# Row-maximum scores on the two 64-row halves of the array, and the second layer's weights loaded and split in earlier stages

## The chip, the cores and the metric

The kernel runs on one core of one Trainium2 chip. The metric is the device time of one execution in microseconds (us), lower is better. The engines are named as the profile names them: PE is TensorE (PEld its weight loads), DVE is VectorE, ACT is ScalarE, POOL is GpSimd, SP is SyncE, which here issues nearly all DMAs.

## The reference

Two layers over x, 16 x 512 rows of 256. What is computed, cut to what matters here:

```
xn = layernorm(x)
# layer 0: a fast-weight block whose result does not need the states here,
# and a mixture of 16 experts, two per row
x  = x + L0_attn(xn) + (xn + routed(xn) + shared(xn))
# layer 1
xn = layernorm(x)
h  = rms_norm(xn) * (gamma + 1)
qkv = h @ w_qkv                       # 256 x 3072, 16 heads of 64
sim = (q * 64**-0.5) @ k.T            # 512 x 512 per head and batch
attn = softmax(sim)                   # exp(sim - rowmax) / sum
out = (attn @ v) reshaped @ w_out     # 1024 x 256
x  = x + out + (xn @ ternary(weight) * alpha + bias)
```

Products with more precision than one fp32r pass are made from two halves of each number: `hi` is the rounded number, `lo` the rest, and a product is hi x hi + hi x lo + lo x hi (`three`).

## The kernel before, in words

Four stages follow each other, each in its own block that ends with all engines joined.

`route` (0 to about 355 us) normalises the rows, makes the queries of layer 0 and its hidden products (`hidden`, L632: pairs of matmuls on array rows 0 to 63 and 64 to 127), picks two experts per row and scatters rows to `rows_dram` (POOL). Beside it the experts' weights are loaded in 16 pieces (`raw`, SP), ACT makes their `hi` half (L419) and DVE the `lo` half (L542, `weights_low`); all 16 `lo` pieces stand at the end of DVE's order, 4 and 4 in the last step and 8 behind it.

`experts` (to about 508 us) runs over 72 pairs of row tiles: load, turn, multiply with the expert's weights, add the bias, store. `settle` (to about 692 us) gathers two results per row (POOL), adds them, normalises, turns rows to `xT_dram` and makes the base term. Its loop has 16 windows `w` of two units; SP also loads a first 512 KB piece of w_qkv into `outs` and gamma.

`phase_b` (to the end) is the attention, written out by hand as a software pipeline of one step `g` per head, 256 heads. Its prologue loads the rest of w_qkv and w_out in pieces (SP), ACT makes `hi` (L1369, L1371), DVE `lo` (L1469, L1474), and the first steps wait for them. In each step PE runs, in this order: `scores_t(g,0)` (L1635, L1636: 4 matmuls, transposed scores with the row maximum subtracted, feeding exp), `scores(g+1,0)` (L1621: 2 matmuls of 128 rows x 512 columns into the two banks of `psN`, read by DVE's maximum L1498), `weigh(g-1,1)` (6 matmuls into `psV`), `scores_t(g,1)`, `scores(g+1,1)`, then in even steps `kq` for the queries of heads g+2 and g+3 (6 matmuls into `psX`) and in odd steps a unit of values or output (`shared`), `weigh(g,0)`, the turn of the maxima (L1705), and the other of `shared` and `kq` for keys.

The query pair goes through several engines. ACT copies `psX` to `qA` rows 0 to 63 (L1405, one per head), DVE writes the rest `q_lo` to `qA` rows 64 to 127 (L1487), SP copies `qA`'s upper rows to `qB` (L1285). `kA` holds k_hi twice (rows 0 to 63, and a copy by SP, L1280, in rows 64 to 127), so one matmul of 128 rows gives k_hi x (q_hi + q_lo). On ACT and SP the order within an even step is fixed by the code: ACT does exp, high part, exp, then the two copies out of `psV` (L1425 the sums' row into `inverse`, L1426 `outs`), then the two of `qA`; SP does the kA copy, `spread_sums` (L1266, which waits for L1425), then the qB copy. Every engine takes its instructions in order.

Of the kernel before, what the change touches and what calls it, by code (L numbers as in the profile page):

```python
# [73 lines left out]
class Early:  # L74

    def __init__(self, nc, ctx):
        self.xT = [ctx.enter_context(nc.sbuf_tensor(f"xT_{p}", [P, KD, S], F32R)) for p in ("hi", "lo")]
        self.outs = ctx.enter_context(nc.sbuf_tensor("outs", [P, 2, S], F32))  # L80
        self.gamma1 = ctx.enter_context(nc.sbuf_tensor("gamma1", [P, KD], F32))
        self.xt_in, self.k_in, self.gamma_in = [ctx.enter_context(nc.semaphore(n)) for n in ("xt_in", "k_in", "gamma_in")]
# [38 lines left out]

def need(eng, sem, per, n, k):

    if per * n + k > 0 and n >= 0:
        eng.wait_ge(sem, per * n + k)


def route(nc, io, rows, part, region, jobs, kept, ahead, raw, wr_hi, bias_bc, raw_in):
# [3 lines left out]
    XR, XN, XT = 3, 5, 8  # L132
    spare = rows.shape[0] - NE * region
    with ExitStack() as ctx:
# [6 lines left out]
        def bank(name, n=1):  # L141
# [66 lines left out]
        small_in = [sem(f"small_in{i}") for i in range(8)]  # L208
# [5 lines left out]
         rt_dve, rt_act, c_pe, tb_dve, tb_in, br_in, ends_in) = map(sem, (  # L214
             "const_in", "const_pool", "const_dve", "w1_act", "wr_act", "wr_dve", "tern_dve", "tern_pe", "ln_dve", "ln_pool",
             "ln_act", "t_pe", "t_act", "r_pe", "r_act", "r_dve", "z_pool", "zs_dve", "zq_dve", "q_pe", "q_act",
             "g_pe", "g_act", "g_dve", "b_pe", "b_act", "rt_dve", "rt_act", "c_pe", "tb_dve", "tb_in", "br_in",
# [19 lines left out]
        def _(sp):  # L237
# [25 lines left out]
            for v in steps:  # L263
                u = v - 2
                if v == 17:
                    sp.wait_ge(tern_dve, 11)
                    sp.dma_start(bias_bc[:], io["br"].rearrange("e n -> (e n)").partition_broadcast(P)).then_inc(br_in, 16)
                if v == NU - 1:
# [8 lines left out]
                    for k in range(2):  # L277
                        sp.dma_start(kept.table[0:1, k * 2 * P:(k + 1) * 2 * P].rearrange("a (p h) -> a p h", p=P),
                                     jobs_u[:, k]).then_inc(tb_in, 16)
# [5 lines left out]
                if v >= 0 and v < 16:  # L285
                    k, q = v // 8, v % 8
                    cols = slice(q * NE * D // 8, (q + 1) * NE * D // 8)
                    sp.dma_start(raw[:, k, cols], io["wr_t"][k * P:(k + 1) * P, cols]).then_inc(raw_in, 16)
            for r in range(XN):
                sp.wait_ge(sent[r], 16 * TOP * TB * len(range(r, GN, XN)))  # L290
            sp.wait_ge(ends_in, 16 * (NE + spare // P))
            sp.wait_ge(tb_in, 32)
            sp.wait_ge(br_in, 16)
# [62 lines left out]
        def _(a):  # L356
# [10 lines left out]
            for v in steps:  # L367
# [48 lines left out]
                if 4 <= v < 20:  # L416
                    at = weights_of_experts(v - 4)
                    a.wait_ge(raw_in, 16 * (v - 3))
                    a.activation(wr_hi[at], raw[at], ACT.Copy).then_inc(wr_act, 1)  # L419

        @block.vector
        def _(v_):
# [115 lines left out]
            def weights_low(first, end):  # L538
                for c in range(first, end):
                    at = weights_of_experts(c)  # L540
                    v.wait_ge(wr_act, c + 1)
                    v.tensor_tensor(raw[at].bitcast(F32R), raw[at], wr_hi[at].bitcast(F32), ALU.subtract).then_inc(wr_dve, 1)  # L542

            for s in steps:
                f1, f3, f4 = s + 1, s + 3, s + 4
                if s == NU - 1:
                    make_tables()
                    weights_low(0, 4)
# [27 lines left out]
                if s == NU - 1:  # L576
                    weights_low(4, 8)
# [38 lines left out]
            weights_low(8, 16)  # L616
# [94 lines left out]
def experts(nc, io, rows, results, region, jobs, kept, ahead, raw, wr_hi, bias_bc, raw_in):  # L711
    with ExitStack() as ctx:  # L712
# [10 lines left out]
        wr = [wr_hi, raw[:].bitcast(F32R)]  # L723
# [45 lines left out]
        def _(sp):  # L769
# [10 lines left out]
            for n in range(PAIRS):  # L780
# [3 lines left out]
                sp.dma_start(out_dram[n], ys[:, n % 4]).then_inc(y_out[n % 4], 16)  # L784
                if n >= PAIRS - 5 and n < PAIRS - 2:
# [76 lines left out]
def settle(nc, io, results, part, xT_dram, base_dram, early, kept, ahead):  # L862
# [4 lines left out]
    with ExitStack() as ctx:  # L867
# [6 lines left out]
        def bank(name, n=1):  # L874
# [5 lines left out]
        x1 = sb("x1", [P, XR, U, D])  # L880
# [15 lines left out]
        (const_pool, s_dve, v_dve, f_dve, s_act, p_pe, x_act, t_pe, t_act, f_pe, o_dve) = map(sem, (  # L896
            "const_pool", "s_dve", "v_dve", "f_dve", "s_act", "p_pe", "x_act", "t_pe", "t_act", "f_pe", "o_dve"))
# [13 lines left out]
        def _(sp):  # L911
# [10 lines left out]

            for u in range(3, AR):
                load(u)
            for u in range(NU):
# [7 lines left out]
                if u == 3:  # L933
                    for k in range(KD):
# [848 lines left out]
```

## Time and profile before

| what | value |
|---|---|
| median of 3 runs | 2931.93 us (2929.26 to 2936.22) |
| the profiled execution's own time | 2933.54 us |
| its span | 2931.8 us |
| PE busy in the span | 2763.0 us (94%) |
| DVE, ACT, POOL busy | 2102.1, 1857.1, 1969.5 us |
| PE's share of the chain that ended last | 72% |
| mean granted TensorE clock | 0.979 |

The table is of the page's head, its busy times and its chain. A matmul's own length in the trace holds its way through the array as well, and successive matmuls overlap, so what one costs in a stream is read from the distance between starts.

### The profile page before, as it was taken

The numbers are of one execution on the slowest core, as the hardware profiler recorded it, in microseconds if no ns is written. First come the engines' busy times: TensorE is split into PE (matmuls) and PEld (weight loads), VectorE is DVE, ScalarE is ACT, GpSimd is POOL, SyncE is SP. The second block draws the span as 40 slices with busy tenths as digits, with TensorE's granted clock in tenths as the row PEclk, the third lists the DMA queues.
The fourth block names the chain that finished last, engine by engine and source line by source line (L and its number), as shares of the span: only waits on it lengthen the run. The fifth ranks groups of instructions, "written<-read, shape, count | busy, mean of one in ns | idle before, by whom it ended". The sixth has DMA issues, their size and how long they took to land.

```text
span 2931.8 us, 46455 instructions
## 1 busy us (share of the span) xinstructions
PE 2763.0 (94%) x13570; PEld 2044.7 (70%) x13570; DVE 2102.1 (72%) x3548; ACT 1857.1 (63%) x2682; POOL 1969.5 (67%) x1177
## 2 busy tenths in 40 slices
PE   6889798785999999999999999999999999999997
PEld 4555498674677777777777777777777777777775
DVE  6878776786677777777777777777777777777774
ACT  4555332234677777777777777777777777777774
POOL 4667610771676777777777777777777777777775
PEclk8999999898999999999999999999999999999998
DMA  4442388894222222322221222222222222132221
GB/s 132 142 144 97 133 264 266 273 309 152 51 51 56 65 63 48 72 44 65 50 68 43 72 52 59 54 65 63 47 73 44 65 50 68 43 72 52 60 56 43
DMA packets 251933, 266.18 MB, mean 91 GB/s; under 512 B 96064, under 2 KB 196672, under 8 KB 251712
## 3 DMA queue, kind: packets, MB, share of 16 engines
q1 hardware_dynamic: 239552, 231.47, 29.8%
q0 software_dynamic: 12288, 33.57, 3.6%
q8 instruction: 46, 0.75, 0.1%
q14 instruction: 47, 0.39, 0.0%
HBM read 123.37 MB, written 73.92 MB: 67 GB/s over the span
## 4 chain that ended last, share of the span: by engine, by line
PE 72%; ACT 1%; DVE 1%; POOL 1%; DMA 1%; issue 0%; SPq 0%; POOLq 0%; ACTq 0%; DVEq 0%
PE psV_b L1653 8%; PE psV_b L1648 8%; PE psV_b L1649 8%; PE psS_b L1636 8%; PE psS_b L1635 8%; PE psN_b L1621 8%; PE psY_b L1576 4%; PE psX_b L1576 4%; PE psY_b L1578 4%; PE psY_b L1577 4%; PE psX_b L1577 4%; PE psX_b L1578 4%; POOL pp_lo_b L1340 1%; PE psN_b L1705 1%; DVE vals_lo_b L1539 0%
## 5 line engine op out<-in xcount | busy, mean ns | idle before, releaser
L1340 POOL TENSOR_TENSOR pp_lo_b<-pf_b,pp_hi_b 128x1024 fp32r<-128x1024 f32 x512 | 1237.3, 2417 | 596.0 <-ACT pp_hi_b L1386 509.5
L1498 DVE TENSOR_REDUCE negmax_b<-psN_b 128x2 fp32r<-128x1024 f32 x512 | 626.9, 1224 | 332.1 <-PE psN_b L1621 324.4
L1381 ACT ACTIVATE pf_b<-psS_b 128x1024 f32<-128x1024 f32 x512 | 526.1, 1028 | 225.2 <-PE psS_b L1636 222.1
L1635 PE MATMUL psS_b<-qA_b,kA_b 128*128 128x512 f32 x1024 | 405.8, 396 | 7.7 <-DVE qB_b L1522 4.5
L1636 PE MATMUL psS_b<-qB_b,kB_b 68*128 68x512 f32 x1024 | 406.7, 397 | 0.0
L1649 PE MATMUL psV_b<-pp_hi_b,vals_lo_b 128*64 128x512 f32 x1024 | 403.8, 394 | 0.0
L1648 PE MATMUL psV_b<-pp_hi_b,vals_hi_b 128*65 128x512 f32 x1024 | 402.0, 393 | 1.5
L1405 ACT ACTIVATE kA_b<-psX_b 64x512 fp32r<-64x512 f32 x256 | 152.0, 594 | 289.7 <-PE psX_b L1578 284.8
L1621 PE MATMUL psN_b<-kA_b,qA_b 128*128 128x512 f32 x1024 | 322.8, 396 | 5.1 <-DVE negmax_b L1498 4.7
L1653 PE MATMUL psV_b<-pp_lo_b,vals_hi_b 128*65 128x512 f32 x1024 | 320.3, 394 | 5.0 <-POOL pp_lo_b L1340 5.0
L1386 ACT ACTIVATE pp_hi_b<-pf_b 128x1024 fp32r<-128x1024 f32 x256 | 271.6, 1061 | 8.1
L1487 DVE SCALAR_TENSOR_TENSOR kB_b<-psX_b,kA_b 64x512 fp32r<-64x512 f32 x256 | 176.1, 688 | 139.7 <-ACT kA_b L1405 135.7
L1517 DVE CAST pp_hi_b<-pf_b 128x1024 fp32r<-128x1024 f32 x256 | 241.4, 943 | 5.3 <-ACT pf_b L1381 5.3
L1635 PEld LDWEIGHTS psS_b<-qA_b,kA_b 128*128 128x128 f32 x1024 | 193.6, 189 | 66.5 <-DVE qB_b L1522 6.7
L956 POOL DMA_INDIRECT y_s<-results_dram,place x128 | 123.0, 961 | 171.0 <-POOLq L712 132.3
L1621 PEld LDWEIGHTS psN_b<-kA_b,qA_b 128*128 128x128 f32 x1024 | 192.6, 191 | 55.4 <-DVE negmax_b L1498 7.6
L1576 PE MATMUL psX_b<-xT_hi,wqkv_hi_b 128*128 128x512 f32 x512 | 210.8, 412 | 17.0 <-DVE xT_lo L1478 11.5
L1354 POOL TENSOR_TENSOR otf_b<-outs,inverse_b 128x512 f32<-128x512 f32 x128 | 214.6, 1677 | 15.2 <-DMA inverse_b<-inverse_dram 14.2
L1636 PEld LDWEIGHTS psS_b<-qB_b,kB_b 68*128 68x128 f32 x1024 | 193.6, 189 | 40.5
L1653 PEld LDWEIGHTS psV_b<-pp_lo_b,vals_hi_b 128*65 128x65 f32 x1024 | 137.8, 135 | 105.6 <-POOL pp_lo_b L1340 9.2
L1522 DVE TENSOR_TENSOR qB_b<-psN_b,own_tile_b 4x512 fp32r<-4x512 f32 x256 | 173.3, 677 | 42.9 <-PE psN_b L1705 40.9
L1577 PE MATMUL psX_b<-xT_lo,wqkv_hi_b 128*128 128x512 f32 x512 | 203.8, 398 | 0.0
(215 smaller groups left out, 5620.7 us busy)
## 6 DMA issues: line engine op xcount, KB each, us to landing
kA_b<-kA_b SPq DMA_DIRECT2D x128, 256.0 KB, 3.1
qB_b<-qA_b SPq DMA_DIRECT2D x128, 256.0 KB, 2.9
inverse_b<-inverse_dram SPq DMA_DIRECT2D x256, 128.0 KB, 2.9
xs_e<-rows_dram SPq DMA_DIRECT2D x144, 128.0 KB, 3.5
results_dram<-ys_e SPq DMA_DIRECT2D x72, 256.0 KB, 3.8
x_a<-x_dram SPq DMA_DIRECT2D x16, 512.0 KB, 4.8
part_dram<-x_s SPq DMA_DIRECT2D x32, 256.0 KB, 2.1
acc_s<-part_dram SPq DMA_DIRECT2D x32, 256.0 KB, 5.1
```

The costliest lines, as they stand in the source:

```text
L1340: pool.tensor_tensor(pp[1][:, c], pf[:, c], pp[0][:, c].bitcast(F32), ALU.subtract).then_inc(pl_pool, 1)
L1381: a.activation(pf[:, c], psS[:], ACT.Exp).then_inc(exp_act, 1)
L1386: a.activation(pp[0][:, 0], pf[:, 0], ACT.Copy).then_inc(ph_act, 1)
L1498: v.tensor_reduce(negmax[:, n.slot(2), 2 * c:2 * c + 2], psN[:], AX.X, ALU.max, negate=True).then_inc(mx_dve, 1)
L1576: pe.matmul(out, lh, rh, start=start, stop=False)
L1577: pe.matmul(out, lh, rl, start=False, stop=False)
L1621: mm = pe.matmul(psN[:, t], qA[:, s, i * P:(i + 1) * P], kA[:, s], start=True, stop=True)
L1635: pe.matmul(psS[:, t], kA[:, s, keys], qA[:, s], start=True, stop=False)
L1636: mm = pe.matmul(psS[:, t], kB[:, s, keys], qB[:, s], start=False, stop=True)
L1648: pe.matmul(psV[0:DH + 1, g.slot(2)], values(0, h, i), pp[0][:, c, t], start=(i == 0), stop=False)
L1649: pe.matmul(psV[0:DH, g.slot(2)], values(1, h, i), pp[0][:, c, t], start=False, stop=False)
L1653: mm = pe.matmul(psV[0:DH + 1, g.slot(2)], values(0, h, i), pp[1][:, c, t], start=False, stop=(i == TB - 1))
```

## The change

Four things change.

(1) The scores for the maxima use only the hi halves. Of each pair of matmuls into `psN` the first takes array rows 0 to 63 (`qA`, `kA` upper rows), the second rows 64 to 127, for which q_hi must stand in the lower rows of `qB`. So `qB` and `kB` are laid out anew with 128 rows: q_hi and k_lo go to rows 64 to 127, the maxima and ones to rows 0 to 3, and the rest of rows 0 to 63 is set to zero at the start. The qB copy becomes one DMA per head with a semaphore each, and `scores(n,0)` waits for it.

(2) ACT's two copies to `qA` move ahead of its two copies out of `psV`.

(3) w_qkv and w_out are loaded whole in the experts' stage (three DMAs, at n = 16, 28, 40) into a tile of their own, and split in `settle`: 16 pieces of 512 columns, two per window from w = 2 on ACT and a window later on DVE; the first batch's rows are split there too.

(4) The hi and lo halves of the experts' weights and of the second layer's share two long-lived tiles; the experts' raw pieces pass through a ring of two, and their `lo` pieces are made one per step of `route` and not at its end.

```
 def experts / sync:
+                if n in (16, 28, 40):
+                    second.load(sp, (n - 16) // 12)
 def route / sync, vector:
-                if v >= 0 and v < 16:
+                c = v - 1
+                if 0 <= c < 16:
+                    need(sp, wr_dve, 1, c - RW, 1)
...
+                weights_low(s - 3)
                 if s == NU - 1:
                     make_tables()
-                    weights_low(0, 4)
...
-                if s == NU - 1:
-                    weights_low(4, 8)
...
-            weights_low(8, 16)
 def settle:
+            return range(min(max(2 * (w - 2), 0), PIECES), min(max(2 * (w - 1), 0), PIECES))
...
+                for i in pieces_of(w):
+                    split_high(i)
...
+                for i in pieces_of(w - 1):
+                    split_low(i)
 def phase_b:
-        kB = sb("kB", [DH + TB, 4, S], F32R)
-        qB = sb("qB", [DH + TB, 4, S], F32R)
+        kB = sb("kB", [P, 4, S], F32R)
+        qB = sb("qB", [P, 4, S], F32R)
+        top, low_half = slice(0, DH), slice(DH, 2 * DH)
 sync:
                 if g.const % 2 == 0:
                     spread_sums(g)
                 if p is not None:
-                    after(sp, kq_act, 4, p, 4)
-                    sp.dma_start(qB[0:DH, two].bitcast(F32), qA[0:DH, two].bitcast(F32)).then_inc(dup_q, 16)
+                    for j in range(2):
+                        slot = 2 * p.slot(2) + j
+                        after(sp, kq_act, 4, p, 3 + j)
+                        sp.dma_start(qB[low_half, slot].bitcast(F32), qA[top, slot].bitcast(F32)).then_inc(dup_q[j], 16)
 gpsimd, vector:
+            pool.memset(qB[top].bitcast(F32), 0.0).then_inc(ready, 1)
-            v.memset(kB[DH:DH + TB].bitcast(F32), 1.0).then_inc(const_dve, 1)
+            v.memset(kB[top].bitcast(F32), 0.0).then_inc(const_dve, 1)
+            v.wait_ge(const_dve, 1)
+            v.memset(kB[0:TB].bitcast(F32), 1.0).then_inc(const_dve, 1)
 scalar:
                     exp(1)
+                if p is not None:
+                    after(a, kq_pe, 2, p, 2)
+                    part(qA, 0, DH ** -0.5)
+                    part(qA, 1, DH ** -0.5)
                 m = g + -1
...
-                if p is not None:
-                    after(a, kq_pe, 2, p, 2)
-                    part(qA, 0, DH ** -0.5)
-                    part(qA, 1, DH ** -0.5)
 tensor:
                 if c == 0:
                     p = pair_at(n, 0)
                     after(pe, dup_k, 16, p, 16)
-                    after(pe, kq_dve, 4, p, 4)
+                    after(pe, dup_q[n.const % 2], 16, p, 16)
                     after(pe, mr_dve, 1, n + -1, 1)
...
                 for t in range(2):
-                    i = 2 * c + t
-                    mm = pe.matmul(psN[:, t], qA[:, s, i * P:(i + 1) * P], kA[:, s], start=True, stop=True)
+                    i, (rows, left) = 2 * c + t, ((top, qA), (low_half, qB))[t]
+                    mm = pe.matmul(psN[:, t], left[rows, s, i * P:(i + 1) * P], kA[rows, s], start=True, stop=True)
```

The order of ACT in one even step, before: the copies out of `psV` stand ahead of the two of `qA`.

```order
L1381 ACTIVATE pf_b<-psS_b 128x1024 [waits pl_pool_b,st_pe_b]
L1425 ACTIVATE inverse_b<-psV_b 1x512 [waits nm_pool_b,pv_pe_b]
L1426 ACTIVATE outs<-psV_b 64x512
L69 REGISTER_ALU
L1405 ACTIVATE qA_b<-psX_b 64x512 [waits kq_pe_b]
L1405 ACTIVATE qA_b<-psX_b 64x512
L1442 ACTIVATE ot_hi_b<-otf_b 128x512 [waits xl_dve_b,o_pe_b,nm_pool_b]
```

And of the change:

```order
L1413 ACTIVATE pf_b<-psS_b 128x1024 [waits pl_pool_b,st_pe_b]
L69 REGISTER_ALU
L1434 ACTIVATE qA_b<-psX_b 64x512 [waits kq_pe_b]
L1434 ACTIVATE qA_b<-psX_b 64x512
L1458 ACTIVATE inverse_b<-psV_b 1x512 [waits nm_pool_b,pv_pe_b]
L1459 ACTIVATE outs<-psV_b 64x512
```

The copies to `qA` moved from behind the two `psV` copies to ahead of them. On SP, before (waits are the semaphores by name; nm_act is raised by the `inverse` copy, kq_act by the copies to `kA` and `qA`):

```order
L1280 DMA kA_b<-kA_b 64x1024 [waits kq_act_b]
L1266 DMA spread_b<-inverse_b 128x1x4 [waits nm_act_b]
L1285 DMA qB_b<-qA_b 64x1024 [waits kq_act_b]
L1295 DMA inverse_dram<-spread_b 128x2x4 [waits nm_dve_b]
L1299 DMA inverse_b<-inverse_dram 64x512 [waits inv_out_b]
```

And of the change:

```order
L1321 DMA kA_b<-kA_b 64x1024 [waits kq_act_b]
L1312 DMA spread_b<-inverse_b 128x1x4 [waits nm_act_b]
L1328 DMA qB_b<-qA_b 64x512 [waits kq_act_b] x2
L1338 DMA inverse_dram<-spread_b 128x2x4 [waits nm_dve_b]
L1342 DMA inverse_b<-inverse_dram 64x512 [waits inv_out_b]
```

The qB copy is two DMAs of half the size and still stands behind the one that waits for nm_act. On PE, at the start of an odd step, before:

```order
L1635 MATMUL psS_b<-qA_b,kA_b 128x512 [waits exp_act_b,dup_q_b,mr_dve_b]
L1636 MATMUL psS_b<-qB_b,kB_b 128x512
L1621 MATMUL psN_b<-kA_b,qA_b 128x512 [waits mr_dve_b,kq_dve_b,dup_k_b]
L1621 MATMUL psN_b<-kA_b,qA_b 128x512
L1648 MATMUL psV_b<-pp_hi_b,vals_hi_b 65x512 [waits v_dve_b,ph_dve_b]
```

And of the change:

```order
L1629 MATMUL psS_b<-qA_b,kA_b 128x512 [waits exp_act_b,kq_dve_b,mr_dve_b]
L1630 MATMUL psS_b<-qB_b,kB_b 128x512
L1615 MATMUL psN_b<-kA_b,qA_b 128x512 [waits mr_dve_b,dup_q0_b,dup_k_b]
L1615 MATMUL psN_b<-kA_b,qB_b 128x512
L1642 MATMUL psV_b<-pp_hi_b,vals_hi_b 65x512 [waits v_dve_b,ph_dve_b]
```

The scores for the maxima now wait for the qB copy of their pair (dup_q), where they waited for DVE's `lo` parts, and the transposed scores of the head wait for those instead of the copy.

## Rows read from the trace of the kernel before

**Rows 1.** Busy time by stage: us, busy PE, PEld, DVE, ACT, POOL, PEclk, DMA.

```profile
352.00:505.00 153.00, 137.23 (x1154) 132.74 (x1152) 104.66 (x218) 43.82 (x73) 18.21 (x32) 0.97 0.84 259
...
560.00:680.00 120.00, 101.84 (x569) 86.50 (x568) 103.92 (x367) 40.33 (x84) 84.19 (x88) 0.97 0.94 301
...
692.00:731.00 39.00, 18.55 (x49) 12.75 (x50) 24.43 (x32) 18.43 (x27) 0.81 (x5) 0.71 0.39 118
...
900.00:2800.00 1900.00, 1898.28 (x8940) 1404.98 (x8939) 1375.49 (x1760) 1371.09 (x1803) 1409.96 (x672) 1.00 0.25 59
```

**Rows 2.** Longest wait of PE's weight loads, 900 to 2800 us: total us, times, longest.

```profile
PEld psV_b L1648 <- DVE vals_lo_b L1539: 6.9, 13, 0.5
```

**Rows 3.** All matmuls into psN of L1621: ns min/median/max, first and last start.

```profile
L1621 PE MATMUL psN_b<-kA_b,qA_b x1024: 388/394/794, 714.4 to 2889.4; 128*128 128x512 f32 x171
```

**Rows 4.** Timeline of PE in the attention: start us, us, what.

```profile
1109.72 0.40 PE L1636 MATMUL psS_b<-qB_b,kB_b 68*128 68x512 f32 x1
...
1109.96 0.63 PE L1621 MATMUL psN_b<-kA_b,qA_b 128*128 128x512 f32 x2
...
1110.42 0.39 PE L1648 MATMUL psV_b<-pp_hi_b,vals_hi_b 128*65 128x512 f32 x1
```

**Rows 5.** Timeline of PE in the route stage, last row settling (narrow windows).

```profile
260.82 0.85 PE L667 MATMUL psR_a<-wq_a,xt_a 128*128 128x272 f32 x3
...
261.60 0.49 PE L632 MATMUL psG_a<-acc_s,w_a 64*128 64x256 f32 x2
...
261.60 0.70 PE L632 MATMUL psG_a<-acc_s,w_a 64*128 64x256 f32 x4
...
262.35 0.38 PE L632 MATMUL psG_a<-acc_s,w_a 64*128 64x256 f32 x2
...
262.67 0.44 PE L677 MATMUL psQ_a<-ident_f,x_s 128*128 128x128 f32 x2
...
659.26 1.89 PE L1093 MATMUL psF_s<-wtern,xrt_s 128*128 128x256 f32 x8
```

**Rows 6.** Timeline around one query pair: PE, ACT, then SP's queue.

```profile
1105.91 0.39 PE L1578 MATMUL psX_b<-xT_hi,wqkv_lo_b 128*128 128x512 f32 x1
...
1104.48 1.03 ACT L1381 ACTIVATE pf_b<-psS_b 128x1024 f32<-128x1024 f32 x1 [0.36 <-PE psS_b L1636]
...
1105.54 0.59 ACT L1425 ACTIVATE inverse_b<-psV_b 1x512 f32<-1x512 f32 x1
...
1106.77 1.21 ACT L1405 ACTIVATE qA_b<-psX_b 64x512 fp32r<-64x512 f32 x2
...
1106.15 0.50 SPq L1266 DMA_DIRECT2D spread_b<-inverse_b  x1
...
1108.01 0.47 SPq L1285 DMA_DIRECT2D qB_b<-qA_b  x1
```

**Rows 7.** DMA issues: KB each, median us from issue to landing.

```profile
qB_b<-qA_b SPq DMA_DIRECT2D x128, 256.0 KB, 2.9
...
out_dram<-acc_b SPq DMA_DIRECT2D x64, 128.0 KB, 1.7
```

**Rows 8.** Timeline of DVE at the end of the route stage.

```profile
340.38 2.59 DVE L542 TENSOR_TENSOR wr_raw<-wr_raw,wr_hi 128x512 fp32r<-128x512 f32 x4
...
348.00 4.90 DVE L542 TENSOR_TENSOR wr_raw<-wr_raw,wr_hi 128x512 fp32r<-128x512 f32 x8
```

**Rows 9.** Timeline at the attention's start: DVE, ACT, PE, ACT.

```profile
692.46 1.76 DVE L1460 MEMSET kB_b<- 4x2048 f32 x1 [3.02 <-PEq L867]
...
694.46 1.33 ACT L1369 ACTIVATE wqkv_hi_b<-outs,gamma 128x512 fp32r<-128x512 f32 x2 [10.65 <-DVE gamma L1462]
...
698.22 0.77 PE L1576 MATMUL psX_b<-xT_hi,wqkv_hi_b 128*128 128x512 f32 x1 [11.49 <-DVE xT_lo L1478]
...
729.57 1.02 ACT L1381 ACTIVATE pf_b<-psS_b 128x1024 f32<-128x1024 f32 x1
```

More of the change, by code:

```diff
@@ L125, in need, with route @@
         eng.wait_ge(sem, per * n + k)
-def route(nc, io, rows, part, region, jobs, kept, ahead, raw, wr_hi, bias_bc, raw_in):
+def route(nc, io, rows, part, region, jobs, kept, ahead, wr, raw, bias_bc):
     x_dram = io["x"].rearrange("(g t p) d -> g p t d", t=TB, p=P)
@@ L131, in route @@
     NU = GN * GU
-    XR, XN, XT = 3, 5, 8
+    XR, XN, XT, RW = 3, 5, 8, 2
     spare = rows.shape[0] - NE * region
@@ L708, in _, with experts @@
                     pe.matmul(psB[:, 0, 0:1], masks[:, 2], delta[:, 0:1], start=True, stop=True).then_inc(tern_pe, 1)
-def experts(nc, io, rows, results, region, jobs, kept, ahead, raw, wr_hi, bias_bc, raw_in):
+def experts(nc, io, rows, results, region, jobs, kept, ahead, second, wr, bias_bc):
     with ExitStack() as ctx:
@@ L859, in _, with settle @@
                 mm.then_inc(y_pe, 1)
-def settle(nc, io, results, part, xT_dram, base_dram, early, kept, ahead):
+def settle(nc, io, results, part, xT_dram, base_dram, early, kept, ahead, second, room):
     NU = part.shape[0]
@@ L961, in _, with pieces_of, split_high @@
                 gather(u)
+        def pieces_of(w):
+            return range(min(max(2 * (w - 2), 0), PIECES), min(max(2 * (w - 1), 0), PIECES))
+        PIECES = len(second.pieces)
+        ROWS_AT = 12
         @block.scalar
         def _(a):
+            def split_high(i):
+                source, (hi, lo), k = second.pieces[i]
+                if k is None:
+                    a.wait_ge(second.w_in[1], 16)
+                    a.activation(hi, source, ACT.Copy).then_inc(w_act, 1)
+                else:
+                    a.wait_ge(second.w_in[0], 16 * KD)
+                    a.wait_ge(gamma_dve, 1)
+                    a.activation(hi, source, ACT.Copy, scale=early.gamma1[:, k:k + 1]).then_inc(w_act, 1)
             for w in range(NW + 1):
@@ L1594, in kq @@
                 first = (1 if which == 0 else 0) * H * DH + p.slot(HP) * P
-                if p.reg is None and p.const in (0, HP // 2):
-                    split(which if p.const == 0 else 4 + which)
                 b = Step(p.reg, 1, p.const // HP)
@@ L1663, in shared @@
                     rows = slice(t * P, (t + 1) * P)
-                    if b.reg is None and b.const == 0 and t == 0:
-                        split({"V": 2, "O": 6}[kind] + half)
                     if kind == "V":
@@ L1729, in two_layers @@
             ahead = Ahead(nc, first, io, part)
-            with ExitStack() as hold:
-                raw = hold.enter_context(nc.sbuf_tensor("wr_raw", [P, KD, NE * D], F32))
-                wr_hi = hold.enter_context(nc.sbuf_tensor("wr_hi", [P, KD, NE * D], F32R))
-                bias_bc = hold.enter_context(nc.sbuf_tensor("bias_bc", [P, NE * D], F32))
-                raw_in = hold.enter_context(nc.semaphore("wr_raw_in"))
-                route(nc, io, rows, part, region, jobs, kept, ahead, raw, wr_hi, bias_bc, raw_in)
-                experts(nc, io, rows, results, region, jobs, kept, ahead, raw, wr_hi, bias_bc, raw_in)
-            settle(nc, io, results, part, xT, base, early, kept, ahead)
+            wr = [w[:].rearrange("p (k n) -> p k n", k=KD) for w in early.halves]
+            bias_bc = first.enter_context(nc.sbuf_tensor("bias_bc", [P, NE * D], F32))
+            route(nc, io, rows, part, region, jobs, kept, ahead, wr, early.outs, bias_bc)
+            second = Second(nc, first, io, early)
+            experts(nc, io, rows, results, region, jobs, kept, ahead, second, wr, bias_bc)
+            settle(nc, io, results, part, xT, base, early, kept, ahead, second, bias_bc)
         phase_b(nc, io, xT, base, early)
```

182 lines of the change are left out of this document (78 added, 104 removed).

## The prediction

> **What bounds the kernel now.** I read the busy time by stage first. From 900 to 2800 us, inside the attention, PE is busy 1898.3 of 1900 us, the other engines 1371 to 1410 of 1900 [rows 1]; its longest wait there totals 6.9 us [rows 2]. So PE's stream of matmuls is the bound of the attention, which starts near 700 us and is three quarters of the time, and whatever lengthens that stream by a step is paid in full. A step is one head, 256 in all, 128 pairs of heads: the first maxima's scores start at 714.4 and the last at 2889.4, 2175 us or 17.0 per pair of steps [rows 3]. The wait for several engines at the attention's start (PE busy 18.6 of 39 us) and the tail of the route stage are the other places where time lies open [rows 1]. Settling has DMA at 0.94 and DVE at 103.9 of 120 us: two resources near their limit [rows 1].
>
> The maxima's scores are 1024 matmuls, 512 pairs, with a median length of 394 ns [rows 3]. The distance between starts tells what they cost: the pair starts at 1109.96, the matmul before it at 1109.72 and the one behind it at 1110.42, so a pair costs 0.46 us and one matmul of 512 columns 0.23 [rows 4]. If two could run at once, a pair would cost 0.23: a gain of 512 x 0.23 = 118 us.
>
> **Part 1, the pair on two halves of the rows.** The route stage already has such pairs (L632, 64 rows x 128). Full-array passes of 256 columns (L1093, 8 in 1.89 us, one lasting about 0.38) start (1.89 - 0.38) / 7 = 0.216 us apart. The four pairs of L632 start at 261.60, at 261.60 + 0.70 - 0.38 = 261.92, and the last at 262.35: from the second to the fourth 0.43 us, 0.215 per pair of two [rows 5]. So the halves do run side by side and a pair costs what one costs.
>
> But the rows show what the going in and out costs. The full-array L667 (272 columns, one lasting 0.39) starts (0.85 - 0.39) / 2 = 0.23 apart, its last at 261.28. The second pair of L632 should then start at 261.28 + 0.23 + 0.216 = 261.73; it starts at 261.92, 0.20 late. Going out, the last pair starts at 262.35 and L677 (128 columns, 0.11 apart, lasting 0.27) has its second start at 262.67 + 0.44 - 0.27 = 262.84, against 262.35 + 0.216 + 0.11 = 262.68: 0.16 late [rows 5]. Both times the new matmul's weight load comes only when the old stream has left the array: the first pair lasts 0.49 where a later one lasts 0.38, and that 0.1 us is the weights being loaded in the open. Nothing like it stands where full matmuls of other shapes follow each other (68 rows, 128, 65 columns in rows 4: 0.23 and 0.24).
>
> Each of the 512 pairs stands alone between full-array matmuls, so each pays both ways: 0.20 + 0.16, less 0.23 saved, plus 0.02 for the second half's later start = +0.15 us. Bounds: if the switch costs nothing in fp32r, -0.21 per pair (rival (b)); within the forecast +0.11 with an exit of 0.12, and +0.19 with an exit as dear as the entry.
>
> The Trainium skill, TensorEngine Tiling (Array Packing), has a rule for each side. Its section Overview promises up to 2x where the contraction is at most 64; by that alone the sum would be -118 us for this part. Its section Key Properties says that changing the tiling mode, not just the tile, drains TensorE; by that the pair is not bought at half price, and the trace agrees, with 0.20 and 0.16 us.
>
> **Part 2, the wait for q's copy.** Before, the maxima's scores needed q's upper rows and DVE's `lo` rows; the DMA copy of q was needed only a step later. Now the second half reads the copy, so PE waits for that DMA. One pair of heads: the query product ends at 1105.91 + 0.39 = 1106.30 (call it E) and the scores that now need the copy start at 1109.96 [rows 4, 6]. Between them PE has 3.66 us of other work, and that is all the cover there is.
>
> What must happen inside it: ACT is free before E (exp ended 1105.51), so the moved copies start at E + 0.03 and take 1.21 for the two. Next is the sums' row, 0.59. SP stands behind it: its queue has the small DMA `spread_b`, which waits for that row, ahead of the copy of q; before, it was issued at 1106.15, right when the row ended, and its issue takes 0.50. So the first copy of q is issued at E + 0.03 + 1.21 + 0.59 + 0.50 and some 0.09 of gaps between them = E + 2.42 [rows 6]. It was issued at E + 1.71 before: moving ACT's copies ahead does not make the DMA earlier, since SP keeps its order and the row it waits for is now later.
>
> Landing takes 2.9 us for the 256 KB of before and 1.7 for a 128 KB copy to DRAM [rows 7]. The new copy has 128 KB; I take 2.5, nearer to the row with the same tiles, and keep 1.7 and 2.9. It lands at E + 4.92, PE sees it 0.04 later and must load weights in the open, 0.10: the scores start at E + 5.06, 1.40 us late. The switch into the halves is hidden in this wait, and leaving costs 0.22 + 0.16 + 0.02 = 0.40 against 0.46. So 1.34 us for each such pair (0.54 to 1.74). It happens once per two heads; the second head's copy, issued 0.5 us behind, has a whole step more. Queued behind the waiting matmul on PE is everything: `weigh`, exp's scores, the next products. ACT, DVE and POOL have 25% free and only follow; nothing they do is late next.
>
> Sum for the attention's steps: 128 x 1.34 = 172 us, and the other 384 pairs 384 x 0.15 = 58 us: +230 us.
>
> The maxima without q_lo, 128 rows where 68 were in L1636 and the moved partitions cost nothing: 68 and 128 rows both go at 0.23 [rows 4]. DVE's `lo` of q is needed a step later than before and its `lo` of k was needed then already.
>
> **Part 3, what the weights' move gives.** At the attention's start PE's first product waited until 698.22 and the first exp came at 729.57, with splits on ACT and DVE in between [rows 9]. With the weights and the first rows split, the start hangs on DVE's memsets: two of 1.76 us instead of one, so PE starts near 696. From there: keys 2.6 us cold, values 2.6, queries 2, copy on ACT 0.6, DMA 2.5, scores and maxima of the first head some 6, keys, transposed scores, the table load: I count the first exp near 716, 13 us earlier (6 to 16).
>
> Route: four of DVE's pieces (2.59 us) and four more stood ahead of the last products and 4.90 us behind them [rows 8]. In the steps they fall into DVE's waits for ACT, 0.65 us each; what ends the stage is the last part's store, so I take 4 us gained (from 5 gained to 5 lost if the steps have no gap). Experts: 4.2 MB more at 259 GB/s and 0.84 share is 16 us of transfers beside PE's 137 of 153 us, in three lumps of some 5 us, and x is loaded five pairs ahead: 2 us lost (0 to 6). Settling: 16 pieces, ACT 0.66 and DVE 0.65 each [rows 8, 9], two per window of about 10 us, in which DVE has 1.3 us free against 1.3 added, while 0.5 MB less is loaded: 2 us lost (-2 to +8). Together -13 us (-25 to +12).
>
> **The sum.** +230 - 13 = +217 us against the profiled execution's own 2933.5 us, which is 1.6 us over the median of the runs: 3150 us, or 3149 against the median.
>
> **Rivals.**
> (a) The copy lands in time, only the switch is paid: 512 x 0.15 - 13 = +64, about 2996. For it: the copy of 1.7 us would take half of the wait away. Against: even then 0.54 us stays, and the order of SP's queue is in the code.
> (b) fp32r matmuls switch without a drain, the copy is still late: -0.21 x 384 + 128 x 1.19 - 13 = +59, about 2991. For it: no fp32r pair is in the trace. Against: what the rows show is the wait for the array to empty and the bare weight load, and neither is a matter of the number format.
> (c) Neither: the full gain, 118 + 13: about 2801, faster. That needs both of (a) and (b). It decides if the switch costs under 0.12 each way and the copy comes within 3.66 us of E.
> (d) It doesn't do what it says: the two halves run one after the other in fp32r and pay the switches too: 0.23 more on 512 pairs, about 3267.
>
> **How the numbers follow.** Forecast 0.81; (a) 0.05, (b) 0.05, (c) 0.05, (d) 0.04. The forecast's own bounds: low 128 x 0.54 + 384 x 0.11 - 25 = +86 (3018), high 128 x 1.74 + 384 x 0.19 + 12 = +308 (3240); the ends of all terms hardly meet, so 3040 to 3235 holds nearly all of it and hence 0.8. What can be told from no change is 0.2%, 6 us. Faster by more: (c) and little of the rest, 0.06; within: 0.02; slower: 0.92.
>
> **What would show it.** In the changed profile the matmuls of `psN` should come in pairs with starts under 0.04 us apart; the matmul behind a pair 0.40 us after it, the first pair of a step with no wait 0.3 us after its predecessor and its own length 0.1 longer. Half of the steps should show PE idle for 1.2 to 1.5 us before `psN`, released by the DMA `qB_b<-qA_b`, and a two-step period near 18.8 us instead of 17.0. SP should issue the first copy right behind `spread_b`, 2.4 us after the query product. The granted clock should stay at its upper level, 2.4 GHz, in the steps. The attention's first exp should come some 13 us earlier after the stage's start. I am wrong if the period is under 17.6 us, if PE's idle time before `psN` is not a DMA's, or if the gap behind a pair is 0.23 us.

## The result and the profile after

The changed kernel takes 3131.18 us (median of 4 runs, 3127.27 to 3137.37) against 2930.6 us before (4 runs): ratio 1.068, 95% interval 1.066 to 1.070, 200 us slower. The profiled execution took 3137.37 us, span 3135.6. The time lies where the prediction put it, in the attention's steps, though two of its terms missed in opposite directions.

First PE's busy share. These are the span, busy times and the chain's shares of the page after:

```profile
span 3135.6 us, 46501 instructions
...
PE 2831.5 (90%) x13570; PEld 1916.1 (61%) x13570; DVE 2152.4 (69%) x3551; ACT 1837.8 (59%) x2684; POOL 1965.0 (63%) x1178
...
PE 70%; issue 4%; DVE 2%; DMA 0%; POOL 0%; ACT 0%; POOLq 0%; SPq 0%; DVEq 0%
```

As many matmuls as before take longer, and the chain now has 4% (some 120 us) in which PE waits with no releaser named. The same stretches by stage as [rows 1] (experts, attention's start, attention):

```profile
364.00:525.00 161.00, 141.13 (x1152) 138.08 (x1152) 103.31 (x215) 43.06 (x72) 13.65 (x24) 0.93 0.83 262
...
712.00:743.00 31.00, 17.16 (x47) 11.41 (x47) 13.93 (x17) 6.94 (x11) 2.54 (x6) 0.67 0.13 34
900.00:2800.00 1900.00, 1796.22 (x8205) 1184.12 (x8203) 1306.85 (x1617) 1240.57 (x1650) 1283.55 (x614) 1.00 0.23 54
```

In the attention PE was busy 1898 of 1900 us and is now busy 1796; it issues 8205 matmuls in that time instead of 8940, with the granted clock still at 1.00, the level of 2.4 GHz. The experts' stage has the same 1152 matmuls, in 161 us. The matmuls into psN and what PE waited for, which answer to [rows 2] and [rows 3]:

```profile
L1615 PE MATMUL psN_b<-kA_b,qA_b x512: 462/498/503, 732.8 to 3092.3; 64*128 64x512 f32 x171
L1615 PE MATMUL psN_b<-kA_b,qB_b x512: 490/498/503, 732.8 to 3092.3; 64*128 64x512 f32 x171
...
PE psN_b L1615 <- issue: 113.7, 126, 1.3
...
PE psY_b L1575 <- DVE xT_lo L1486: 15.2, 15, 1.1
```

Two lines of 512 stand where one of 1024 stood, 498 ns each instead of 394. There are 126 waits before psN, nearly one per pair of heads, 0.9 us on average. The timeline of PE shows both kinds of pair. The upper rows are one without a wait (they answer to [rows 4]), the lower ones the pair behind the query product:

```profile
1125.33 0.40 PE L1630 MATMUL psS_b<-qB_b,kB_b 128*128 128x512 f32 x1
1125.65 0.50 PE L1615 MATMUL psN_b<-kA_b,qA_b 64*128 64x512 f32 x1
1125.66 0.50 PE L1615 MATMUL psN_b<-kA_b,qB_b 64*128 64x512 f32 x1
1126.09 0.44 PE L1642 MATMUL psV_b<-pp_hi_b,vals_hi_b 128*65 128x512 f32 x1
1126.37 0.40 PE L1643 MATMUL psV_b<-pp_hi_b,vals_lo_b 128*64 128x512 f32 x1
...
1111.82 0.39 PE L1577 MATMUL psX_b<-xT_hi,w_lo 128*128 128x512 f32 x1
...
1115.66 0.40 PE L1630 MATMUL psS_b<-qB_b,kB_b 128*128 128x512 f32 x1
1116.97 0.47 PE L1615 MATMUL psN_b<-kA_b,qA_b 64*128 64x512 f32 x1 [0.91 <-issue]
1116.97 0.50 PE L1615 MATMUL psN_b<-kA_b,qB_b 64*128 64x512 f32 x1
1117.40 0.44 PE L1642 MATMUL psV_b<-pp_hi_b,vals_hi_b 128*65 128x512 f32 x1
```

The two halves start 0.003 us apart by the median of all pairs, so they do run side by side, in fp32r too. Around the upper pair the starts are 0.32, 0.43 and 0.28 us apart. From L1630 to L1643 that is 1.04 us where four full matmuls take 4 x 0.23 = 0.92. The weight loads of the same stretch show where the time goes:

```profile
1125.10 0.19 PEld L1630 LDWEIGHTS psS_b<-qB_b,kB_b 128*128 128x128 f32 x1
...
1125.65 0.18 PEld L1615 LDWEIGHTS psN_b<-kA_b,qA_b 64*128 64x128 f32 x1 [0.36 <-issue]
1125.65 0.18 PEld L1615 LDWEIGHTS psN_b<-kA_b,qB_b 64*128 64x128 f32 x1
...
1126.08 0.13 PEld L1642 LDWEIGHTS psV_b<-pp_hi_b,vals_hi_b 128*65 128x65 f32 x1 [0.25 <-issue]
```

The load for the full matmul of 1125.33 begins at 1125.10, 0.23 us ahead, behind the matmul before it. The loads of the pair, and of the full matmul after it, begin only when their own matmuls do: they are in the open, with nothing to hide them.

In the lower piece the query product ends at 1111.82 + 0.39 = 1112.21 (E), and the scores start at E + 4.76 (4.71 by the median of 122 such places, 3.67 before). SP's queue around it, as in [rows 6]:

```profile
1113.96 0.51 SPq L1312 DMA_DIRECT2D spread_b<-inverse_b  x1
1114.57 1.19 SPq L1328 DMA_DIRECT2D qB_b<-qA_b  x2
```

The first copy of q is issued at E + 2.36 behind spread_b, and PE goes on 2.40 us after that. The row of DMA issues gives the landing:

```profile
qB_b<-qA_b SPq DMA_DIRECT2D x194, 128.0 KB, 2.3
```

By stage, from the two profiled executions (us; the boundaries are the starts of the experts' first and last matmul, of the last store of `base` and of the first exp):

| | before | after | difference |
|---|---|---|---|
| start to the experts' first matmul | 360.6 | 364.3 | +3.7 |
| experts | 141.7 | 160.0 | +18.4 |
| settling, to the last store | 187.2 | 187.9 | +0.8 |
| from there to the first exp | 40.1 | 30.3 | -9.8 |
| first exp to the end | 2204.0 | 2394.8 | +190.8 |
| sum | 2933.5 | 3137.4 | +203.9 |

The period, the time from one pair of heads to the next (two steps), went from 16.952 to 18.409 us (medians): 1.457 x 128 = 186 us of the last row.

### The profile page after: what moved, and what is told of

It is laid out like the page before. It is cut to its first block, busy times and chain, and to the rows that moved or that the text cites. A ratio compares the mean times of both kernels' runs of the same rounds, so it can differ in the third digit from the quotient of the medians.

```text
span 3135.6 us, 46501 instructions
## 1 busy us (share of the span) xinstructions
PE 2831.5 (90%) x13570; PEld 1916.1 (61%) x13570; DVE 2152.4 (69%) x3551; ACT 1837.8 (59%) x2684; POOL 1965.0 (63%) x1178
## 4 chain that ended last, share of the span: by engine, by line
PE 70%; issue 4%; DVE 2%; DMA 0%; POOL 0%; ACT 0%; POOLq 0%; SPq 0%; DVEq 0%
PE psV_b L1642 8%; PE psV_b L1643 7%; PE psV_b L1647 7%; PE psS_b L1629 7%; PE psS_b L1630 7%; PE psN_b L1615 7%; PE psY_b L1575 5%; PE psX_b L1575 5%; PE psY_b L1577 4%; PE psY_b L1576 4%; PE psX_b L1577 4%; PE psX_b L1576 4%; DVE xT_lo L1486 1%; DVE negmax_b L1506 1%; PE psN_b L1697 0%
## 5 line engine op out<-in xcount | busy, mean ns | idle before, releaser
L1642 PE MATMUL psV_b<-pp_hi_b,vals_hi_b 128*65 128x512 f32 x1024 | 415.5, 406 | 0.2 <-DVE vals_lo_b L1547 0.2
L1643 PE MATMUL psV_b<-pp_hi_b,vals_lo_b 128*64 128x512 f32 x1024 | 404.7, 395 | 0.0
L1630 PE MATMUL psS_b<-qB_b,kB_b 128*128 128x512 f32 x1024 | 402.1, 393 | 0.0
L1615 PE MATMUL psN_b<-kA_b,qA_b 64*128 64x512 f32 x512 | 251.0, 490 | 115.7 <-issue 113.7
L1615 PEld LDWEIGHTS psN_b<-kA_b,qA_b 64*128 64x128 f32 x512 | 93.6, 183 | 305.0 <-issue 257.8
L1615 PE MATMUL psN_b<-kA_b,qB_b 64*128 64x512 f32 x512 | 254.4, 497 | 0.0
L1575 PE MATMUL psX_b<-xT_hi,w_hi 128*128 128x512 f32 x512 | 222.2, 434 | 12.8 <-DVE ident_b L1568 9.9
L1434 ACT ACTIVATE qA_b<-psX_b 64x512 fp32r<-64x512 f32 x256 | 152.2, 594 | 132.1 <-PE psX_b L1577 128.9
L1525 DVE CAST pp_hi_b<-pf_b 128x1024 fp32r<-128x1024 f32 x256 | 217.9, 851 | 5.8 <-ACT pf_b L1413 5.8
L1630 PEld LDWEIGHTS psS_b<-qB_b,kB_b 128*128 128x128 f32 x1024 | 192.2, 188 | 41.3
```

The costliest lines, as they stand in the source:

```text
L1434: a.activation(dst[0:DH, 2 * p.slot(2) + j], psX[j * DH:(j + 1) * DH, 0], ACT.Copy, scale=scale).then_inc(kq_act, 1)
L1575: pe.matmul(out, lh, rh, start=start, stop=False)
L1615: mm = pe.matmul(psN[:, t], left[rows, s, i * P:(i + 1) * P], kA[rows, s], start=True, stop=True)
L1630: mm = pe.matmul(psS[:, t], kB[:, s, keys], qB[:, s], start=False, stop=True)
L1642: pe.matmul(psV[0:DH + 1, g.slot(2)], values(0, h, i), pp[0][:, c, t], start=(i == 0), stop=False)
L1643: pe.matmul(psV[0:DH, g.slot(2)], values(1, h, i), pp[0][:, c, t], start=False, stop=False)
```

## The experiments

All times are medians; ratios are against the kernel before on the same chip (its medians there were 2932 to 2934 us), since chips differ by a few us.

**a_full: full rows, the wait kept.** q's lower rows are added with it, as before.

```diff
                     after(pe, dup_q[n.const % 2], 16, p, 16)
+                    after(pe, kq_dve, 4, p, 4)
-                    i, (rows, left) = 2 * c + t, ((top, qA), (low_half, qB))[t]
-                    mm = pe.matmul(psN[:, t], left[rows, s, ...], kA[rows, s], ...)
+                    i = 2 * c + t
+                    mm = pe.matmul(psN[:, t], qA[:, s, ...], kA[:, s], ...)
```

> The changed kernel, with the maxima's scores on all 128 rows again (q's lower rows with them), while the wait for the copy of q stays. Theory: a pair on halves that stands alone costs 0.11 to 0.15 us more than a full pair, from the changed kernel's own starts (before a matmul of 512 columns 0.233; around a pair on halves three starts span 1.04 to 1.08 where four times 0.233 is 0.93). Then 384 pairs without a wait give back 42 to 58 us and the 128 that wait give back nothing or lose 0.06 each: 3131 - 35 to 3131 - 58, so 3073 to 3096, and the wait before the first scores of every other step stays near 1 us. Rival: the halves are cheap or even a gain in fp32r and the whole loss is the wait; then full rows cost 0.21 us x 384 = 80 us more: 3211, or at least no less than 3131.

3106.5 us, ratio 1.058 (1.056 to 1.060): 25 us less than with halves, outside the 35 to 58 expected. The sign is the theory's, the size not. The trace has the reason, a longer wait:

```profile
1108.01 0.70 PE L1616 MATMUL psN_b<-kA_b,qA_b 128*128 128x512 f32 x2 [1.14 <-DMA qB_b<-qA_b]
```

The copy was issued at 1105.38, so PE goes on 2.63 us later instead of 2.40. One more semaphore stands at the head of these scores, and the load is one of 128 rows; what makes the 0.23 us is not shown. By the medians these scores start 0.25 us later after the query product than in the changed kernel (E + 4.96 against 4.71). 128 x 0.25 us is 32 us, and with it the full rows are worth 57. The run has a second use: here the trace puts the wait down to the DMA by name, which for the changed kernel it called "issue".

**b_first: the copies of q first on SP's queue.**

```diff
-                if g.const % 2 == 0:
-                    spread_sums(g)
                 if p is not None:
                     for j in range(2):
                         ...
                         sp.dma_start(qB[low_half, slot]..., qA[top, slot]...)
+                if g.const % 2 == 0:
+                    spread_sums(g)
```

> The changed kernel, with SyncE issuing the two copies of q ahead of the DMA that waits for the sums' row. Theory: the wait of PE is the copy's, and it is late because of its place in SP's queue. The first copy is then issued some 0.7 us after the query product instead of 2.36 and lands 2.3 us later, at 3.0, inside the 3.67 us that PE has: the wait of 1.04 us goes, and those 128 pairs pay the switch instead (0.11 to 0.15): 3131 - 128 x 0.9 = 3016 (3005 to 3030), with a two-step period of 17.5 us instead of 18.41. Rival: PE's idle time before the scores is the drain of the array or its weight load and not the DMA (the trace names no DMA): 3131. Second rival: the sums' row now leaves later and something behind it becomes late: between the two.

2999.3 us, ratio 1.021 (1.019 to 1.023), period 17.455: 132 us less. SP's queue now reads

```profile
1107.37 1.13 SPq L1326 DMA_DIRECT2D qB_b<-qA_b  x2
1108.55 0.60 SPq L1312 DMA_DIRECT2D spread_b<-inverse_b  x1
```

and PE

```profile
1106.31 0.40 PE L1577 MATMUL psX_b<-xT_hi,w_lo 128*128 128x512 f32 x1
...
1110.50 0.50 PE L1615 MATMUL psN_b<-kA_b,qA_b 64*128 64x512 f32 x1
```

with the copy at E + 0.66 (E = 1106.71), and the scores start with no wait, at E + 3.74 by the median; nothing behind the sums' row became late. The wait was the copy's, and the order of SP's queue made it: shown. 0.954 us less in the period are 122 us. The 15 waits of 1.0 us for `xT_lo`, one per batch, went with it: they are in the traces of the changed kernel, a_full and d_small, where the copy is late, and not in this one.

**c_both: both edits.**

> Both edits at once: full rows for the maxima's scores, and SP issues the copies of q first. Theory: the switch and the wait are all of what the attention's steps lost, so the two-step period returns to 16.95 us: 3131 - 186 = 2945. What then stays over the kernel before (2931) is the weights' move: 3.7 us in the route stage, 18.4 in the experts', 0.8 in settling, 9.8 less at the attention's start, 13 in all: 2944. Rival, the prediction's own size of the weights' move (-13): 2918.

2933.4 us, ratio 0.999 (0.9975 to 1.0003), period 16.883. The steps are back, and 0.07 us better than before. The time is 11 us under what was expected: 9 are these 0.07 us, which k_68s below explains. Against b_first the four pairs of two steps gave (17.455 - 16.883) / 4 = 0.143 us each: that is the net price of a pair on halves.

**e_serial: both matmuls on the upper 64 rows, one after the other.**

```diff
-                    ... ((top, qA), (low_half, qB))[t]
+                    ... ((top, qA), (top, qA))[t]
```

> The kernel of b_first (halves, SP issues the copies of q first; 2999 us, two-step period 17.455), with both matmuls of a pair of the maxima on the upper 64 rows, so that nothing runs side by side. Theory: going into and out of 64-row matmuls costs what it cost there, and only the saving of 0.23 us per pair is gone: four pairs x 0.23 = 0.92 more per two steps, period 18.4, 2999 + 118 = 3117, against full rows (c_both, 16.883): 0.37 us per pair for the way in and out alone. Rival: what costs is the pairing (two weight loads and two streams at once share something), and 64 rows alone switch for nothing: then the pair costs what a full pair does, period 16.9, 2933.

3158.6 us, ratio 1.077 (1.075 to 1.078), period 18.607: 0.43 us per pair over full rows, 0.06 more than the theory. The rival is out: 64 rows alone pay. Of the 42 us over the expected 3117, the period's excess over 18.4 is 26; waits for `xT_lo`, 15 with 21.9 us in all, came back in this trace as well. What the theory lacked is in the form of the pair,

```profile
1121.21 0.73 PE L1615 MATMUL psN_b<-kA_b,qA_b 64*128 64x512 f32 x2
1121.87 0.45 PE L1642 MATMUL psV_b<-pp_hi_b,vals_hi_b 128*65 128x512 f32 x1
```

0.73 us for two, against 0.62 in a full pair: their starts are 0.335 us apart (median), not 0.23. That the second load is in the open as well is the likely reading of the added 0.1 us. So running side by side is worth 0.43 - 0.143 = 0.29 us against running one after the other on the same half, and still doesn't pay for the way in and out.

**g_68: both on rows 0 to 67.**

```diff
+                    after(pe, kq_dve, 4, p, 4)
...
-                    ... ((top, qA), (low_half, qB))[t]
+                    ... (slice(0, DH + 4), qA)
```

> The kernel of b_first, with both matmuls of a pair on rows 0 to 67 of q and k (4 of the 64 lower rows with them), one after the other. Theory: the price is that of a matmul on 64 rows or fewer among full ones, and 68 rows are still the full array, as the transposed scores on 68 rows that follow a 128-row matmul in 0.235 us: as with 128 rows, period 16.88, 2933. Rival: fewer rows than the neighbours' cost in any case: over 17.3, near 3000 or more.

2929.3 us, ratio 0.999 (0.998 to 1.000), period 16.897: four rows more than 64, and the whole price is gone. It hangs on whether a matmul stays within 64 rows, and not on its having fewer rows than its neighbours. (The added wait is the one that c_both has too.)

**d_small: the weights in 16 pieces, every third pair of tiles.**

```diff
-                if n in (16, 28, 40):
-                    second.load(sp, (n - 16) // 12)
+                if n >= 8 and n % 3 == 2 and (n - 8) // 3 < len(second.sources):
+                    second.load(sp, (n - 8) // 3)
```

The list of the loads and the counts that `settle` waits for change with it (left out here).

> The changed kernel, with the second layer's weights loaded in the experts' stage as 16 pieces of 256 KB, one every third pair of tiles from the ninth on, instead of three loads of 1.5, 1.5 and 1 MB. Theory (lumps): the stage grew by 18.4 us because each of the three loads holds the loads of x back for longer than the five pairs of lead cover; 16 small pieces are covered, and the time is 3131 - 13 to 3131 - 18: 3113 to 3118. Rival (bandwidth): the stage is bound by what the DMA engines move, 4.2 MB at 259 GB/s are 16 us wherever they stand in it: 3131, within 3 us.

3126.3 us, ratio 1.0645 (1.062 to 1.067) against 1.068 (1.066 to 1.070): some 5 to 10 us less by the medians, outside what either theory expected, and the two intervals overlap. The trace is plainer: the experts' stage takes 148.4 us instead of 160.0. First the lump (one of the three large loads) in the changed kernel, SP, PE, and windows of 5 us and of 1 us:

```profile
402.01 0.47 SPq L148 DMA_DIRECT2D w_raw<-w_qkv_dram  x1
...
412.76 0.72 PE L866 MATMUL psT_e<-ident_r,xs_e 128*128 128x128 f32 x4 [5.11 <-DMA xs_e<-rows_dram]
...
405.00:410.00 5.00, 2.66 (x23) 2.43 (x22) 2.88 (x6) 0.60 (x1) 0.00 (x0) 1.00 0.96 304
410.00:415.00 5.00, 2.23 (x12) 2.27 (x13) 0.69 (x1) 0.60 (x1) 0.00 (x0) 0.64 1.05 364
415.00:420.00 5.00, 5.00 (x34) 5.00 (x34) 2.32 (x6) 1.20 (x2) 0.00 (x0) 0.67 0.56 181
420.00:425.00 5.00, 5.00 (x47) 5.00 (x47) 4.01 (x9) 1.55 (x3) 0.00 (x0) 1.00 0.61 191
...
412.00:413.00 1.00, 0.23 (x2) 0.27 (x3) 0.00 (x0) 0.00 (x0) 0.00 (x0) 0.50 1.08 370
417.00:418.00 1.00, 1.00 (x6) 1.00 (x6) 0.75 (x2) 0.27 (x1) 0.00 (x0) 0.50 0.11 38
419.00:420.00 1.00, 1.00 (x11) 1.00 (x10) 0.88 (x3) 0.60 (x1) 0.00 (x0) 1.00 0.76 220
```

A load of 1.5 MB (landing 9.8 us after its issue) holds back x, and PE stands idle for 5.11 us. While it does, the granted clock falls to 0.50, the lower level of 1.2 GHz, and stays there to 418: 5.5 us of PE's work, so that 34 matmuls fit into 5 us where 47 fit at 1.00. In this trace the clock falls at each of the three lumps. What PE waited for from 366 to 500 us, before and in the changed kernel:

```profile
PE psT_e L838 <- DMA xs_e<-rows_dram: 1.4, 3, 0.6
...
PE psT_e L866 <- DMA xs_e<-rows_dram: 15.5, 4, 5.1
```

14 us are waits for x, and PE's busy time for the same matmuls grew by 4 us (137.2 to 141.1): together 18 of the 18.4, about 6 per lump. With pieces the same stage reads

```profile
361.00:510.00 149.00, 136.87 (x1152) 132.16 (x1152) 103.10 (x214) 43.06 (x72) 13.90 (x25) 0.98 0.90 280
```

with no fall of the clock behind the stage's start, 280 GB/s where it was 262, and still 6.7 us over the 141.7 of before. Those are short waits for x. They are not simply the time of the transfers: the same pieces from ACT's queue leave 2 to 5 us of them (j_actsmall and l_last below).

**f_actq: c_both, with the three large loads on ACT's queue.**

```diff
-                if n in (16, 28, 40):
-                    second.load(sp, (n - 16) // 12)
+                if n in (16, 28, 40):
+                    second.load(a, (n - 16) // 12)
```

> The kernel of c_both (full rows, copies of q first; 2933.4 us), with the second layer's three large loads issued by ACT on its own queue instead of SP's, at the same pairs of tiles. Experts' stage so far: 141.7 us before, 156.6 to 160.0 with three lumps on SP's queue, 148.4 with sixteen pieces. Theory: the lumps hold back x's loads because they stand ahead of them in one queue; on another queue both share the engines, x's loads only slow down, and the stage takes 148 us, 2933 - 9 = 2924. Rival: the DMA engines work them off in the order of issue whatever the queue: 158 us, 2933.

2926.2 us, ratio 0.997 (0.996 to 0.999), by the number near the theory, but its trace contradicts that reading: the experts' stage takes 156.4 us, against 156.6 to 160.0 in the kernels with lumps on SP's queue. Moving a lump to another queue doesn't take it out of x's way in this trace. It is of an execution of 2932.9 us, the time of c_both; where the 7 us between the medians lie stays open.

**h_best: c_both with the 16 pieces.**

> Full rows, copies of q first, and the weights in sixteen pieces (c_both and d_small together). Theory: the effects add up: 2933.4 less the 8 to 10 us that the experts' stage gave back in d_small's trace = 2925, 0.3% below the kernel before (2933.5 on this chip). Rival: d_small's median moved by only 4.9 us and settling took 3 us more in its trace; then 2929, no difference from before.

2919.3 us, ratio 0.995 (0.993 to 0.997): faster than both kernels, and 6 us better than the 2925 expected.

**i_weights: the weights' move alone,** the attention's steps in the order of before.

```diff
-                    for j in range(2):
-                        ...
+                    after(sp, kq_act, 4, p, 4)
+                    sp.dma_start(qB[low_half, two]..., qA[top, two]...)
...
                     a.activation(outs[mine, r], psV[values, m.slot(2)], ACT.Copy)...
+                if p is not None:
+                    after(a, kq_pe, 2, p, 2)
+                    part(qA, 0, DH ** -0.5)
+                    part(qA, 1, DH ** -0.5)
```

The maxima's scores are on full rows and wait for kq_dve, and the transposed scores wait for the copy, as before (left out here).

> The weights' move alone: the changed kernel's stages, with the attention's steps as in the kernel before (full rows, ACT's copies of q behind the sums' row, one copy of q by DMA for both heads, needed a step later). Theory, from the traces of c_both and the changed kernel: the experts' stage is 16 us longer, the attention's first exp comes 10 us earlier, the rest within 3: 8 us slower than before, 2941, with a two-step period of 16.95. Rival, the prediction's own size: 13 us faster, 2920. Second rival: 2933, because the period of 16.88 in c_both comes from the weights' move and not from ACT's order of copies.

2925.9 us, ratio 0.998 (0.9975 to 0.999): 5 us faster, where I expected 8 slower. The period is 16.882, so the second rival was on the right track: c_both's shorter steps don't come from ACT's order. The new theory was the layout: the second matmul of the transposed scores has 128 rows now, 68 before.

**k_68s: i_weights with that matmul on 68 rows.**

```diff
-                    mm = pe.matmul(psS[:, t], kB[:, s, keys], qB[:, s], ...)
+                    mm = pe.matmul(psS[:, t], kB[0:DH + TB, s, keys], qB[0:DH + TB, s], ...)
```

> The kernel of i_weights (2925.9 us, two-step period 16.88), with the second matmul of the transposed scores on rows 0 to 67 instead of 0 to 127, as many rows as in the kernel before (it leaves the product of k's low part with q out, but for 4 of its 64 rows). In the kernel before the starts around that matmul are 0.233 to 0.238 us apart, in i_weights 0.230 to 0.231. Theory: 68 rows make each start some 0.004 us later than 128, 16 to 20 such starts per two steps are the 0.08 us of period between the two kernels: period 16.95, 2925.9 + 10 = 2936. Rival: the 0.08 us come from what the weights' move changed elsewhere (where the tiles lie, which engine is late): 2926.

2935.7 us, ratio 1.001 (1.000 to 1.002), period 16.949: both numbers as the theory had them. 68 rows in this place cost 0.067 us per two steps, 9 us in all. It is no price of every matmul on 68 rows: in g_68 eight others per two steps had 68 rows, and the period grew by 0.014. What sets the two places apart was not tested. The run also gives the weights' move by itself: with the period of before, the median is 2.6 us over it.

**j_actsmall and l_last: pieces on ACT's queue,** on top of h_best and of i_weights.

> The kernel of h_best (full rows, copies of q first, weights in sixteen pieces; 2919.3 us), with the pieces issued by ACT on its own queue. Theory: each piece on SP's queue holds x's loads back by its own length, and on another queue they share; the experts' stage was 148 to 151 us with pieces on SP's queue and 141.7 with no such load at all, so up to 5 us less: 2914. Rival: what is left is the DMA engines' time for 4 MB, or the pieces' small descriptors, and the queue is no matter: 2919.

> The kernel of i_weights with the second layer's weights in sixteen pieces on ACT's own queue. Theory: what j_actsmall gained over c_both by that (2933.4 to 2914.5, in its trace 12 us of the experts' stage) comes on top of i_weights, whose steps are as short as c_both's and lack its longer stops: 2925.9 - 12 to - 19, so 2907 to 2914. Rival: the experts' stage is no shorter here and the gain was the chip's: 2926.

2914.5 us, ratio 0.994 (0.993 to 0.995), and 2915.0 us, ratio 0.994 (0.992 to 0.996). The experts' stage took 146.3 and 143.8 us, against 151.4 in h_best and 148.4 in d_small. The interval of j_actsmall overlaps h_best's, so that the queue helps is likely, not settled. These two are the fastest kernels of the case, 18 us under the one before. l_last misses its expected range by 1 us. It has the old order of ACT's and SP's work and is as fast as j_actsmall, so the order seems to be no matter once the halves are gone.

## Why the prediction came out right

**Halves side by side, with a price both ways: right.** Starts 0.003 us apart, 0.43 behind the pair (0.40 predicted), 0.32 ahead of it (0.3), length 0.1 longer. The price of +0.15 per pair measured as 0.143 (c_both against b_first). It could be taken from other matmuls, those of the route stage [rows 5]: that answers rival (b), which hoped that fp32r switches free. g_68 and e_serial place the price in the 64-row form itself. The Trainium skill, TensorEngine Tiling (Array Packing), section Key Properties, has the rule that a change of tiling mode drains TensorE. The trace agrees in the sign: each lonely pair costs 0.143 us although it saves a matmul. The page's section Overview has a speedup of up to 2x; no pair here gets it.

**The wait for q's copy: right in place and cause, 0.24 us too large in size.** The copy is issued at E + 2.36 (2.42 predicted), because SP's queue keeps spread_b ahead; b_first shows that this alone made the wait. The mis-sized term is the landing: 2.5 us taken between rows of 1.7 and 2.9 [rows 7], 2.3 measured, with PE seeing it 2.35 to 2.40 us after the issue (medians) and no further 0.10 for weights. The period against i_weights, the same layout without halves, is 1.53 longer; less three pairs of 0.143 that leaves 1.10 for the pair that waits, against 1.34.

**"68 and 128 rows both go at 0.23": failed, by 9 us.** [rows 4] shows 0.23 and 0.24 around a matmul of 68 rows, and I rounded both to the same. At 1900 us of nothing but matmuls the third digit counts: k_68s.

**The steps' sum of +230 was 186,** then: 128 x 1.10 + 384 x 0.143 - 9 = 187. That is an account and no test, since all its terms come from the same periods; the tests are b_first, c_both and k_68s. Once per batch PE also waits 1.0 us for the low part of the next rows (15.2 us in the rows above, none in b_first), which the prediction didn't have.

**The weights' move of -13 failed at the experts' term.** "Three lumps of some 5 us, x is loaded five pairs ahead: 2 us lost (0 to 6)" measured 18.4. Cover was counted in pairs and not in time: five pairs are 10 us at best, the lump lands in 9.8, and the DMA engines were near their limit already (0.84 of their time). The fall of the clock with each wait was not in it at all. The start gained 9.8 of the 13. Route: 4 gained were predicted; later by 3.7 in the profile after, but the first matmul of the experts stands between 357.4 and 365.9 in the 13 traces with this route stage (median 361.5, before 360.6), so a gain of 4 isn't there and a loss can't be told from one profile. All in all k_68s puts the move at +2.6 us (0 to +7), inside the range of -25 to +12, away from -13.

**The forecast, +217, met +201** because the steps fell 44 us short and the front ended some 26 over by the two profiles. The place and the cause of the loss were right; that the total came within 16 us is in part luck, since one term was 44 us too high and the other 26 too low. Without the experiments the -13 would have been believed.

**The sign that wasn't there.** "Released by the DMA qB_b<-qA_b" was to show in the waits; the trace writes "issue". Distances from the issue gave the same answer, and a_full had the name. A trace that names no releaser is no evidence against one.

## What to carry to other kernels

One pair of half-height matmuls alone among full ones saves 0.23 us and costs 0.37 (the 0.143 net and these 0.23), so leave the rows full, or group the pairs. Grouping was not tried in the attention; the only sign for it is the route stage, where pairs in a row go at 0.215 us each [rows 5]. When a consumer is made to need a DMA earlier, count from the producer along the issuing engine's queue, everything ahead of it included; a small transfer that waits for something else there was worth 122 us here, and swapping two statements gave it back. Break a background load into pieces that land in less than the prefetch covers: a stall cost its own 5 us here and then 5.5 us of work at the lower clock.

## What the runs showed of the hardware

- A 64-row matmul behind another with new weights on the same half starts 0.335 us after it (512 columns), a full one or one on 68 rows 0.23.
- In the transposed scores the second matmul on 128 rows is slightly faster than on 68: 0.067 us per two steps with 8 such matmuls (i_weights, k_68s). Eight matmuls on 68 rows in the maxima's scores cost 0.014 (g_68, c_both).
- In a wait of 5.11 us in the experts' stage the granted clock fell to 0.50 (1.2 GHz) and stayed there for the next 5.5 us of work. From 900 to 2800 us, where the waits before the scores are 1.0 us at most, it read 1.00.
- The three large loads made the experts' stage as long from ACT's queue as from SP's (156.4 us in one trace, against 156.6 to 160.0).
- Two matmuls on the two 64-row halves start 0.003 us apart, in fp32r; alone among full ones such a pair costs 0.143 us more than the two full matmuls.
